# A two-layer graph network: batched read-back of the last slot table, an early half projection, and a moved bias

### What is the reference?

```python
h = relu(layernorm(x))
x = x + gat(h, edge_index, W, a_src, a_dst, bias)        # softmax over a node's edges, then elu

h2 = relu(layernorm(x))
alpha = concat([h2[row], h2[col]], -1) @ weight           # weight is 256 x 128
alpha = edge_attr * alpha                                 # row = src, col = dst
sums = segment_sum(alpha, row)
counts = segment_sum(ones, row)
x = x + sums / maximum(counts, 1) + bias1
```

### Which lines change?

The fifth table is read back in 17 batches of six blocks, each with one transfer, one mask instruction, twelve matmuls and two adds. The projection with the upper half of the weight no longer waits for the final stage: in each of the 49 steps of the scatter stage two blocks of h2 are loaded, transposed, copied, projected and stored to `g_table`. The final stage loads that table, transposes only the sums, and forms the transposes of the next chunk ahead; GpSimd adds the weighted part there. The second bias is added by GpSimd in the middle stage. The ring of PSUM banks for block sums has three places in place of four.

```diff
+BATCH = 6
+BATCHES = (NB + BATCH - 1) // BATCH
+TURN_GROUPS = NSG // QV
# middle stage, GpSimd
+                pool.wait_ge(s_w1, 16)
+                with pool.Fori(0, NC) as n:
+                    hold(pool, s["centred"], n + 1)
+                    here = agg[:, bass.ds(n * CW, CW)].rearrange("p (b f) -> p b f", f=D)
+                    pool.tensor_tensor(here, here, bias1_row[:, :].unsqueeze(1).broadcast_to([P, CB, D]), ALU.add)
# scatter stage, SyncE
+                def project_in(turn, at):
+                    hold(sp, s_gt, turn * TURN_GROUPS + (at + 1))
+                    sp.dma_start(h2_blk[:], h2_table[bass.ds(at * (2 * P), 2 * P), :].rearrange(
+                        "(b p) f -> p b f", p=P)).then_inc(s_gl, 16)
+                def project_out(turn, at):
+                    hold(sp, s_go, turn * TURN_GROUPS + (at + 1))
+                    sp.dma_start(g_table[bass.ds(at * (2 * P), 2 * P), :].rearrange("(b p) f -> p b f", p=P),
+                                 g_out[:]).then_inc(s_gs, 16)
...
+                                if q == 0:
+                                    project_in(turn, at)
+                                if q == 2:
+                                    project_out(turn, at)
...
+                    scattered(sp, NSG)
+                    rows = BATCH * CAPS[-1] * P
+                    for m in range(BATCHES):
+                        if m > 1:
+                            hold(sp, s_red, late(turn, m - 2) + (RING1 + 1))
+                        sp.dma_start(late_back[m % 2].rearrange("p (b a) c -> p b (a c)", b=BATCH),
+                                     slots[NR - 1][m * rows:(m + 1) * rows, :].rearrange(
+                                         "(b p a) c -> p b (a c)", p=P, b=BATCH)).then_inc(s_late[m % 2], 16)
# scatter stage, VectorE
+                    def late_sums(m):
+                        hold(dve, s_red, late(turn, m) + (RING1 + 1))
+                        for h in range(2):
+                            first = m * BATCH + h * (BATCH // 2)
+                            here = sums[:, first:first + BATCH // 2, :].rearrange("p a c -> p (a c)")
+                            done = dve.tensor_tensor(here, here, ps_late[m % 2][h], ALU.add)
+                        done.then_inc(s_reda, 1)
+                    for m in range(BATCHES):
+                        hold(dve, s_late[m % 2], turn * (16 * ((BATCHES + 1 - m % 2) // 2)) + 16 * (m // 2 + 1))
+                        if m > 1:
+                            hold(dve, s_red, late(turn, m - 2) + (RING1 + 1))
+                        dve.tensor_tensor(late_own[m % 2],
+                                          tags[:, :].unsqueeze(1).broadcast_to([P, 2 * BATCH, P]),
+                                          late_back[m % 2][:, :, RW - 1].unsqueeze(2).broadcast_to([P, 2 * BATCH, P]),
+                                          ALU.is_equal).then_inc(s_mask, 1)
+                        if m:
+                            late_sums(m - 1)
# scatter stage, TensorE
+                                if q == 1:
+                                    hold(pe, s_gl, at * 16 + 16)
+                                    hold(pe, s_go, at + 1)
+                                    for b in range(2):
+                                        tp = pe.transpose(ps_gt[:, b * P:(b + 1) * P], h2_blk[:, b, :], ident)
+                                    tp.then_inc(s_gt, 1)
+                                if q == 3:
+                                    hold(pe, s_gc, at + 2)
+                                    for b in range(2):
+                                        mm = pe.matmul(ps_g[:, b * P:(b + 1) * P], h2_cols[:, b * P:(b + 1) * P],
+                                                       w_top[:], start=True, stop=True)
+                                    mm.then_inc(s_gp, 1)
# scatter stage, ScalarE
+                                if q == 2:
+                                    hold(act, s_gt, turn * TURN_GROUPS + (at + 2))
+                                    hold(act, s_gp, turn * TURN_GROUPS + (at + 1))
+                                    act.activation(h2_cols[:], ps_gt, ACT.Copy).then_inc(s_gc, 1)
+                                if q == 3:
+                                    hold(act, s_gp, turn * TURN_GROUPS + (at + 2))
+                                    hold(act, s_gs, turn * (16 * (TURN_GROUPS + 1)) + (at * 16 + 16))
+                                    act.activation(g_out[:, :, :].rearrange("p b f -> p (b f)"), ps_g,
+                                                   ACT.Copy).then_inc(s_go, 1)
# final stage, GpSimd
-                pool.wait_ge(s_w1, 48)
-                with pool.Fori(0, NC) as n:
-                    here = agg[:, bass.ds(n * CW, CW)].rearrange("p (b f) -> p b f", f=D)
-                    pool.tensor_tensor(here, here, bias1_row[:, :].unsqueeze(1).broadcast_to([P, CB, D]),
-                                       ALU.add).then_inc(s_biased, 1)
+                        hold(pool, s_two, n + 1)
+                        here = agg[:, bass.ds(n * CW, CW)].rearrange("p (b f) -> p b f", f=D)
+                        pool.tensor_tensor(here, here, h2_w[q][:], ALU.add).then_inc(s_biased, 1)
# final stage, VectorE
+                    link(dve.reciprocal(per[q][:], cnt[:]), 2)
+                    link(dve.tensor_tensor(share[q][:], per[q][:], mine[:, :, D + 1], ALU.mult), 3)
                     hold(dve, s_part[q], turn * 16 + 16)
-                    dve.tensor_tensor(h2_w[q][:], h2_in[q][:],
-                                      mine[:, :, D + 1].unsqueeze(2).broadcast_to([P, CB, D]),
+                    hold(dve, s_biased, n + 1)
+                    dve.tensor_tensor(h2_w[q][:], h2_in[q][:], share[q][:, :].unsqueeze(2).broadcast_to([P, CB, D]),
                                       ALU.mult).then_inc(s_two, 1)
-                    link(dve.reciprocal(per[q][:], cnt[:]), 2)
# final stage, TensorE
+                def columns(n):
+                    q = n % 2
+                    if n > 1:
+                        hold(pe, s_twoc, n - 1)
+                    for b in range(CB):
+                        tp = pe.transpose(ps_tt[q][:, b * P:(b + 1) * P], sums[:, n * CB + b, 0:D], ident)
+                    tp.then_inc(s_twot, 1)
+                columns(0)
+                for n in range(NC):
+                    q = n % 2
+                    if n + 1 < NC:
+                        columns(n + 1)
+                    hold(pe, s_twoc, n + 1)
+                    if n > 1:
+                        hold(pe, s_scaled, n - 1)
+                    for b in range(CB):
+                        at = slice(b * P, (b + 1) * P)
+                        mm = pe.matmul(ps_o[q][:, at], mean_cols[q][:, at], w_bot[:], start=True, stop=True)
+                    mm.then_inc(s_proj, 1)
```

More of the change, by code:

```diff
@@ L126, in build @@
     h2_table = dram("h2_table", (AW, D), F32)
+    g_table = dram("g_table", (NP + 4 * P, D), F32)
     slots = [dram(f"slots{r}", (TRASH + (T - PADT + 2) * P, RW), F32) for r in range(NR)]
@@ L586, in build @@
         s_wtc = sem("w0_transpose_copied")
-        s_wa = sem("w0_times_a")
-        s_wext = sem("w0_extended")
         s_tp = sem("h_transposed")
@@ L613, in _ @@
                 dve.tensor_copy(w_t[:], ps_h[0][:, 0, 0:D]).then_inc(s_wtc, 1)
-                dve.wait_ge(s_wa, 1)
-                dve.tensor_copy(wext[:, D:D + 2], ps_h[0][:, 0, D:D + 2]).then_inc(s_wext, 1)
+                dve.wait_ge(s_wt, 2)
+                dve.tensor_copy(wext[:, D:D + 2], ps_h[0][:, 0, D:D + 2]).then_inc(s_wtc, 1)
                 dve.wait_ge(s_x, 32)
@@ L668, in _ @@
                 pe.wait_ge(s_wtc, 1)
-                pe.matmul(ps_h[0][:, 0, D:D + 2], w_t[:], a_cols[:], start=True, stop=True).then_inc(s_wa, 1)
-                pe.wait_ge(s_wext, 1)
+                pe.matmul(ps_h[0][:, 0, D:D + 2], w_t[:], a_cols[:], start=True, stop=True).then_inc(s_wt, 1)
+                pe.wait_ge(s_wtc, 2)
                 pe.sem_inc(s_hwc, 2)
@@ L1307, in build @@
         s_wback = sem("weights_reloaded")
+        s_w1 = sem("w1_loaded")
         st = ExitStack()
+        bias1_row = sb(st, "bias1_row", [P, D])
         w_c = sb(st, "w_c", [P, T])
@@ L1399, in _ @@
                 sp.dma_start(w_c[:], weight_cols).then_inc(s_wback, 16)
+                sp.dma_start(bias1_row[:], bias1.partition_broadcast(P)).then_inc(s_w1, 16)
                 def store(i):
@@ L1427, in build @@
         key = hi_dst
-        sums = sb(agg_stack, "sums", [P, NB + 2, RS])
+        sums = sb(agg_stack, "sums", [P, BATCHES * BATCH, RS])
+        w_top = sb(st, "w_top", [P, D])
+        h2_blk = sb(st, "h2_blk", [P, 2, D])
+        h2_cols = sb(st, "h2_cols", [P, 2 * P])
+        g_out = sb(st, "g_out", [P, 2, D])
         base_now = sb(st, "base_now1", [1, NG], I32)
@@ L1443, in build @@
         own = [own_a[:, 0], own_a[:, 1], own_b[:, 0], own_b[:, 1]]
-        trash_f = sb(st, "trash_f", [P, 1])
```

(130 more changed lines are left out.)

4 lines of the change are left out of this document (2 added, 2 removed), and 2 rows, old and new, of the table SEGMENTS.

### What does the profiler show before the change?

One profiled execution on the slowest core, in us unless ns is written; L12 is line 12 of the kernel. 1 busy time (PEld: TensorE's weight loads), 2 busy tenths in 40 slices (PEclk: granted clock), 3 DMA queues, 4 the chain that ended last, 5 costly groups with the idle time before them and its releaser, 6 DMA issues. The chain is left out here.

```text
span 4957.7 us, 99763 instructions
## 1 busy us (share of the span) xinstructions
PE 2574.2 (52%) x20868; PEld 2437.7 (49%) x20868; DVE 3061.4 (62%) x11809; ACT 2044.7 (41%) x6317; POOL 3213.1 (65%) x3165
## 2 busy tenths in 40 slices
PE   1565555666655555533123333555446664775666
PEld 1455555565655555533113333555446664675555
DVE  3796666666677777765777664655546664443445
ACT  0208888888956655656332121221212221211101
POOL 0266777777777777772027777777777777777702
PEclk9777777767777777755555556767768887888879
DMA  4364544444444444310145557877846654665543
GB/s 144 92 154 100 124 121 124 123 119 124 111 115 122 122 122 122 108 49 16 59 129 180 171 167 213 260 228 237 246 145 170 170 168 133 194 186 149 169 106 107
DMA packets 434062, 706.27 MB, mean 142 GB/s; under 512 B 77558, under 2 KB 197618, under 8 KB 433613
## 3 DMA queue, kind: packets, MB, share of 16 engines
q1 hardware_dynamic: 258218, 343.64, 26.3%
q0 software_dynamic: 100480, 208.40, 14.9%
q10 hardware_dynamic: 74962, 149.74, 8.7%
HBM read 431.45 MB, written 272.43 MB: 142 GB/s over the span
## 5 line engine op out<-in xcount | busy, mean ns | idle before, releaser
L1752 POOL DMA_INDIRECT slots<-val,idx x1568 | 1632.8, 1041 | 517.9 <-issue 477.1
L839 POOL DMA_INDIRECT gath<-h_table,stage x1568 | 1515.3, 966 | 552.7 <-issue 460.1
L1712 ACT ACTIVATE val<-ps_val,w_lo 128x128 f32<-128x128 f32 x1568 | 432.5, 378 | 1707.1 <-PE ps_val L1672 1636.2
L1243 PE MATMUL ps_w<-spread,gath 128*128 128x128 f32 x3136 | 630.6, 384 | 499.9 <-ACT spread L1165 441.0
L1243 PEld LDWEIGHTS ps_w<-spread,gath 128*128 128x128 f32 x3136 | 587.7, 289 | 523.5 <-issue 522.5
L1229 PE MATMUL ps_pick<-tab,onehot 128*128 128x98 bf16 x9408 | 595.8, 233 | 267.0 <-DVE picked L884 238.3
L1229 PEld LDWEIGHTS ps_pick<-tab,onehot 128*128 128x128 bf16 x9408 | 561.5, 114 | 297.6 <-issue 290.0
L1672 PE MATMUL ps_val<-win,pick 128*128 128x128 f32 x3136 | 514.9, 334 | 337.7 <-DVE pick L1581 336.8
L1672 PEld LDWEIGHTS ps_val<-win,pick 128*128 128x128 f32 x3136 | 497.3, 249 | 349.4 <-issue 349.3
L1682 PE MATMUL ps_red<-back,hi_src 128*128 128x130 f32 x2060 | 394.1, 360 | 508.5 <-DVE hi_src L1596 390.4
L1165 ACT ACTIVATE spread<-spread,alpha,neg_alpha 128x128 f32<-128x128 f32 x1568 | 624.3, 480 | 25.3
(11 more groups left out here) (276 smaller groups left out, 2679.5 us busy)
## 6 DMA issues: line engine op xcount, KB each, us to landing
lo_rows<-lo_src_flat SPq DMA_DIRECT2D x196, 256.0 KB
lo_rows<-lo_dst_flat SPq DMA_DIRECT2D x196, 256.0 KB
drow<-dst_flat SPq DMA_DIRECT2D x196, 256.0 KB
slots<-zero_rows ACTq DMA_DIRECT2D x40, 1048.0 KB
back<-slots SPq DMA_DIRECT2D x99, 393.0 KB
slots<-zero_rows ACTq DMA_DIRECT2D x45, 786.0 KB
back<-slots SPq DMA_DIRECT2D x98, 327.5 KB
slots<-zero_rows ACTq DMA_DIRECT2D x13, 2096.0 KB
```

What stands on the lines that cost most here:

```text
L839: pool.indirect_dma_start(gath[:, s, j, :], None, h_table, bass.IndirectOffsetOnAxis(ap=stage[s][:, j:j + 1], axis=0)).then_inc(s_gath[s], 16)
L1243: mm = pe.matmul(ps_w[q][:, 0:W], gath[:, s % RING, j, :], spread[:, q * GT + j, :], start=(j == 0), stop=(j == GT - 1))
L1712: cp = act.activation(val[:, slot, 0:D], ps_val[q][h][:, j, :], ACT.Copy, scale=w_lo[:, bass.ds((first + i * QV) * GT + h * HG + j, 1), 0])
L1752: pool.indirect_dma_start(slots[p], bass.IndirectOffsetOnAxis(ap=idx[q][:, tile:tile + 1], axis=0), val[:, q * GT + tile, :], None).then_i ...
```

### How fast was the old version?

| | us |
|---|---|
| time, median of 3 runs (4955.32 to 4968.74) | 4960.48 |
| profiled execution: its own time | 4959.49 |
| profiled execution: span | 4957.7 |
| GpSimd busy | 3213.1 (65%) |
| VectorE busy | 3061.4 (62%) |
| TensorE busy (matmul) | 2574.2 (52%) |
| ScalarE busy | 2044.7 (41%) |
| scatters of the second layer (L1752): first and last start | 2569.5, 4711.5 |

### What was predicted before the run?

It took TensorE's records to bound the tail, a TensorE, ScalarE, TensorE, VectorE chain the final stage, and GpSimd the scatters. Tail -29, final stage -26, bias +14, scatter stage +8 gave -33, so 4927 us; range 4890 to 4968.

### What happened to the run time?

Faster: a run takes 0.84% less time than it did.

The changed kernel takes 4919.45 us (4916.14 to 4923.04) against 4961.69 us for the kernel before in the same comparison: a ratio of 0.9916, 95% interval 0.9904 to 0.9929. The profiled execution has a span of 4913.6 us, 44.1 us under that of before.

What follows compares the result with a forecast made beforehand.

Steps and rivals of the forecast that it cites:

- The direction: Whole kernel: faster, chance 0.75, against 0.13 for same and 0.12 for slower.
- the gain of the final stage: Final stage: from 118 us to 92 us, 26 us less, with half of the transposes, copies and matmuls gone.
- the tail: Block sums behind the last scatter: batches of six take some 96 us with the start, about 29 us less.
- the two costs: Bias adds in the middle stage, 14 us, and small projections in the scatter stage, 8 us, both added time.
- 6.0 predicted: Final stage: 6.0 us expected for each chunk, beside 8 us of start.
- Putting the transposes a chunk ahead: Final stage: transposes running a chunk ahead, counted within the 26 us gain without a size of its own.
- The sum: Tail: 24 TensorE records at 0.219 us make 5.3 us a batch, about 89 us for 17 batches.
- The bias: Middle stage: 14 bias adds of 2.5 us run beside VectorE; at 1 us lost each, 14 us given back.
- The case for slower: Scatter values held back, 74 us, and bias adds at full 35 us, against 55 us gained: 5015 us; slower 0.12.
- The scatter stage: GpSimd sets the pace; projections add loads and copies off that path, 8 us allowed where it restarts after each table.
- The rival by which TensorE and ScalarE would hold scatter values back: Scatter stage: their tie delays values 1.5 us in each of 49 steps, 74 us; part of slower, chance 0.12.
- VectorE pays for GpSimd's one add a chunk: Final stage: GpSimd's add, 2.5 us once per chunk, slows VectorE; read from L1838's 738 ns for seven elements.

### Why was the prediction right in the sum and wrong in its terms?

The prediction was 4927 us, 33 us less; measured were 42 us less. The direction and the gain of the final stage held. That the sum came so close is in part luck: the tail gave 17 us less than predicted, while the two costs came out 19 us smaller together, and 5 us of the difference lie ahead of the change.

- **Main cause: the final stage, -30.5 us (26 predicted).** It shrank from 117.7 to 87.2 us because half of the projection was done earlier, beside the scatters. With only the bias moved the stage took 113.8 us; with the early half as well, and the tail as before, 87.4 us: 26.4 us. TensorE has 294 records (matmul instructions of the trace) there in place of 588, ScalarE one copy a chunk in place of two, and what is left for TensorE to transpose needs nothing from VectorE; no run separates these. VectorE then sets the pace at 5.7 us a chunk (6.0 predicted) where the round through TensorE, ScalarE and TensorE had taken 6.9 us. Putting the transposes a chunk ahead, which the prediction counted as part of the gain, is worth nothing there: without it the stage took 87.6 us. It helps only with the work whole: with the transposes of the sums alone put ahead the stage took 100.0 us, with all of them put ahead, those that wait for VectorE too, 160.1 us.
- **The tail, -11.9 us (29 predicted): the step that failed.** The sum took 24 records of TensorE at 0.219 us as what bounds a batch, 89 us in all, and left out the transfer. The records took 69 us of the 116.6 us and did not set the pace alone. The profile before already had the wait: VectorE's masks stood 53.7 us for transfers there, 19.1 us of it at the start. With two buffers, a load is issued only when the matmuls of the batch two before are done; then follow 4.6 us of transfer (median), 1.76 us of mask and 2.9 to 5.5 us of matmuls, and two batches share one such round. Timeline of the changed kernel, one round of 12.8 us:

```profile
4741.49 1.76 DVE L1717 TENSOR_TENSOR pick<-tags,val 128x1536 f32<-128x1536 f32 x1 [3.99 <-DMA val<-slots]
...
4743.65 5.54 PE L1801 MATMUL ps_val<-val,pick 128*128 128x130 f32 x24 [4.63 <-DVE pick L1717]
4744.11 1.75 DVE L1717 TENSOR_TENSOR hi_src<-tags,val 128x1536 f32<-128x1536 f32 x1
...
4748.98 3.27 PE L1801 MATMUL ps_val<-val,hi_src 128*128 128x130 f32 x24
...
4754.28 1.76 DVE L1717 TENSOR_TENSOR pick<-tags,val 128x1536 f32<-128x1536 f32 x1 [3.91 <-DMA val<-slots]
```

  TensorE ends a batch at 4749.2 us, the buffer's next mask starts at 4754.3 us: the engines wait for a transfer that they themselves released late. A third buffer, nothing else changed, took the tail from 116.6 to 74.3 us and the kernel to 4876.71 us, 0.9833 of before (0.9816 to 0.9849). The clock moved with the waits: behind each gap TensorE's 24 records took 4.5 to 5.5 us, and with three buffers mostly 2.9 us, at granted clocks of 0.75 and 0.90 over the tail.
- **The bias, +4.0 us in the middle stage (14 predicted).** Right in kind: VectorE's line beside it slowed from 678 to 1454 ns. But of these 9.4 us in all, 5 us lay where VectorE waited for ScalarE anyway: its two waits for it fell from 5.8 to 1.9 us and from 8.9 to 7.8 us. Moved alone, the bias changed nothing: 4956.24 us beside 4959.16, ratio 0.9996 (0.9986 to 1.0007), 3.9 us gained in the final stage and 3.8 lost in the middle. The case for slower counted the bias adds at their full 35 us; the middle stage grew by 4.0 us.
- **The scatter stage, -0.6 us (+8 predicted).** The 49 projections fit beside it: 2141.4 us against 2142.0, and over all runs 2138.9 to 2148.6 us with them and 2138.9 to 2143.0 without, so that a few us either way can't be told. GpSimd's 1,568 scatters still have a mean of 1.04 us. The rival by which TensorE and ScalarE would hold scatter values back did not occur: GpSimd waited for ScalarE's values 49.3 us against 38.4, without a longer stage.
- **5.1 us lay ahead of the change** in copies that it doesn't touch, and differ as much between other runs.

The prediction expected that VectorE pays for GpSimd's one add a chunk in the final stage, and read this from the 738 ns that VectorE's `cnt` line took for seven elements. The price is there, but on another line: `cnt` takes 157 ns after the change. GpSimd's add of the weighted part, 2.08 us a chunk, runs beside VectorE's own add, which works on the chunk before it in the same tile and takes 2.05 us where it takes 1.09 us with GpSimd idle. Two lines of the changed kernel's timeline show it:

```profile
4865.09 2.08 POOL L1948 TENSOR_TENSOR agg<-agg,h_w 128x896 f32 x1 [3.60 <-DVE h_w L1964]
...
4866.06 2.05 DVE L1975 TENSOR_TENSOR agg<-agg,scaled 128x896 f32 x1 [0.24 <-DVE scaled L1969]
```

VectorE's add ends 0.94 us behind GpSimd's. VectorE's `scaled`, which reads PSUM (the memory that TensorE writes to), stays at 1.08 us under the same add. The Trainium skill, "SBUF — State Buffer", section "SBUF: two separate sides", states that VectorE and GpSimd share a pair of ports to SBUF, that one instruction at a time holds it, and that a VectorE instruction with two SBUF inputs needs it against a GpSimd instruction that reads SBUF; the 2.05 us and the 0.94 us agree. No run here took that add away.

The Trainium skill, "DMA: Bandwidth & Descriptors", section "Anatomy of one DMA — SWDGE (gpsimd) path", gives a fixed part of about 2 us and a part by bytes at 436 GB/s, for transfers that GpSimd issues. For a batch of 805 KB that makes 3.9 us, an estimate by that page. Here SyncE issues them, and the measured 4.4 to 6.6 us (median 4.6) is longer.

### What carries over to other kernels?

Cost a batched loop as a round trip, not as the busiest engine's work: transfer, mask and matmuls of one buffer, divided by the number of buffers, and no less than the busiest engine's work. Here two buffers of 805 KB left the engines idle for about 4 us in each pair, and a third gained as much as the whole change. When work is moved off a serial stage, name the engine that will set the pace afterwards: past that point, reordering the others (87.6 against 87.2 us) buys nothing.

### What had not been expected of the hardware

Where TensorE stood 4.2 to 5.5 us before each pair of batches, its granted clock over the tail was 0.75 and the first 24 records behind a gap took 4.5 to 5.5 us; in one such stretch, from 4743.6 to 4749.2 us, the clock was 0.50, the lower of its two levels of 1.2 and 2.4 GHz. With the third buffer TensorE waited 2 us or less at a time behind the first batch; the clock over the tail was 0.90, from 4732 to 4762 us it was 1.00, and 24 records took 2.9 us, 0.12 us a record. Two batches were slower, the first (4.4 us) and one behind a wait of 1.9 us (4.6 us). TensorE's own busy time in the tail was 16 us less with the third buffer; how much of the 42.3 us saved comes from that, no run separates.
